# Inner lines first in the convolutions, statistics in 9 of 12 units, and the last two slabs added by VectorE

### What does this kernel compute?

```python
x = x + _L0_conv_ref(_gn(x), ...)   # 1x1 conv to q, k, v, depthwise 3x3 conv, attention over channels, 3x3 conv out
x = x + _L1_conv_ref(_gn(x))
...
def _L1_conv_ref(feature):          # G = 16 groups, K = 3
    gram = jnp.einsum('bgjcl,bgjdl->bgjcd', motif, motif)
    ...
    nn_idx = jnp.argmin(d2, axis=-1)
    ...
    term = jnp.floor(motif * motif_nn * c_max[..., None, None] / Cg)
    out_ser = motif * batch_mask + term
    ...
    for k in range(K * K):
        ki, kj = (k // K, k % K)
        out = out.at[:, :, :, ki:ki + Hm, kj:kj + Wm].add(ser2[:, :, :, k])
```

### What was edited?

Three parts. In both convolutions TensorE multiplies lines 1 and 2 ahead of lines 0 and 3, with a count on the semaphore after each half; the inner half waits for `side` to be copied out of the bank (`s_made`, `o_s`), the outer half for the outer bank to be read (`y_made`, `o_a`), and the folded output weights are made in the order 1, 2, 0, 3. The statistics of the next image take 9 of the 12 units of a chunk. In the terms the old rows of the last two slabs are loaded into `done_rows` on SyncE's queue at shift 7; VectorE adds the sums in PSUM to them in halves of 8 rows, and SyncE stores each half plainly.

```diff
+        LINES = (1, 2, 0, 3)
...
-                sp.wait_ge(outs, m + 1)
+                sp.wait_ge(outs, 2 * m + 2)
...
                 nc.vector.tensor_tensor(td[:, s, 1], side[:, s, 0], side[:, s, 1], ALU.subtract).then_inc(d_made, 1)
                 dve.wait_ge(d_made, n + 1)
                 dve.wait_ge(t_made, n + 1)
+                dve.wait_ge(conv_done, 2 * n + 2)
                 if n >= 2:
                     dve.wait_ge(qk_hi, n - 1)
                     dve.wait_ge(qk_lo, n - 1)
...
-            for i in range(4):
+            for r, i in enumerate(LINES):
                 taps = slice(3 * i, 3 * i + 3)
-                dve.wait_ge(att_act, 3 + 3 * i + 1)
+                dve.wait_ge(att_act, 3 + 3 * r + 1)
                 nc.vector.tensor_tensor(wfb[0:C, taps, :], taps_of(wide[i])[0:C], wfa[0:C, taps, :], ALU.subtract
                                         ).then_inc(wf_split, 1)
-                dve.wait_ge(att_act, 3 + 3 * i + 3)
+                dve.wait_ge(att_act, 3 + 3 * r + 3)
...
-                dve.wait_ge(outs, n + 1)
+                dve.wait_ge(outs, 2 * n + 2)
...
-                    act.wait_ge(conv_done, 2 * (u - SLOTS) + 2)
+                    act.wait_ge(conv_done, 4 * (u - SLOTS) + 4)
...
-                act.wait_ge(conv_done, n + 1)
+                act.wait_ge(conv_done, 2 * n + 1)
...
-            for i in range(4):
+            for r, i in enumerate(LINES):
                 taps = slice(3 * i, 3 * i + 3)
-                act.wait_ge(att_pe, 4 + i)
+                act.wait_ge(att_pe, 4 + r)
...
-                act.wait_ge(outs, n + 1)
+                act.wait_ge(outs, 2 * n + 1)
...
-            def conv(out, u, slot, j, wa, wb, wc, ready=None):
-
-                for i in range(4):
+            def conv(out, u, slot, j, lines, wa, wb, wc, ready=None):
+
+                for i in lines:
...
+            INNER, OUTER = (1, 2), (0, 3)
...
-                if n >= 2:
-                    pe.wait_ge(y_made, n - 1)
                 bank = ps[n % 2]
                 out = lambda i: bank[:, PLACE[i][0], C2 * PLACE[i][1]:C2 * PLACE[i][1] + C2]
-                conv(out, n // 2, n // 2 % SLOTS, n % 2, k["wa"], k["wb"], k["wc"]).then_inc(conv_done, 1)
+                for lines, free in ((INNER, s_made), (OUTER, y_made)):
+                    if n >= 2:
+                        pe.wait_ge(free, n - 1)
+                    conv(out, n // 2, n // 2 % SLOTS, n % 2, lines, k["wa"], k["wb"], k["wc"]).then_inc(conv_done, 1)
...
-            for i in range(4):
+            for i in LINES:
...
+                r = LINES.index(i)
+                pe.wait_ge(att_act, 3 + 3 * (r + 1))
+                pe.wait_ge(wf_split, 2 * (r + 1))
+
+            for lines in (INNER, OUTER):
+                for j in range(2):
+                    last = conv(at(0, j), ORDER[0], slot_out[0], j, lines, wfa, wfb, wfc,
+                                ready=weights_in if j == 0 else None)
+                last.then_inc(outs, 1)
             for n in range(1, UNITS):
-                if n >= 2:
-                    pe.wait_ge(o_a, n - 1)
-                    pe.wait_ge(o_s, n - 1)
                 if n >= SLOTS:
                     m = n - SLOTS
                     pe.wait_ge(parts_in[(UNITS + m) % 3], reloads_seen(m) + 16 * RELOADS)
-                for j in range(2):
-                    last = conv(at(n, j), ORDER[n], slot_out[n], j, wfa, wfb, wfc)
-                last.then_inc(outs, 1)
+                for lines, free in ((INNER, o_s), (OUTER, o_a)):
+                    if n >= 2:
+                        pe.wait_ge(free, n - 1)
+                    for j in range(2):
+                        last = conv(at(n, j), ORDER[n], slot_out[n], j, lines, wfa, wfb, wfc)
+                    last.then_inc(outs, 1)
...
+    SHARES = 9
...
-                q, first = u // PER_CHUNK, GN * (u % PER_CHUNK) // PER_CHUNK
-                if x_after is not None:
+                q, at = divmod(u, PER_CHUNK)
+                if x_after is not None and at < SHARES:
                     if u % PER_CHUNK == 0:
                         dve.wait_ge(next_in, 16 * (q + 1))
-                    last = chunk_stats(nc, x_next, 0, k["stats"], q, range(first, GN * (u % PER_CHUNK + 1) // PER_CHUNK))
-                    if u % PER_CHUNK == PER_CHUNK - 1:
+                    last = chunk_stats(nc, x_next, 0, k["stats"], q,
+                                       range(GN * at // SHARES, GN * (at + 1) // SHARES))
+                    if at == SHARES - 1:
                         last.then_inc(next_stats, 1)
...
+        LAST = (N - 2, N - 1)
...
+                if sh == 7 and i in LAST:
+                    sp.wait_ge(stored[i % SLOTS], 16 * (i // SLOTS))
+                    sp.dma_start(done_rows[:, i % SLOTS, :], out_p[:, R * i * C:(R * i + R) * C]).then_inc(last_rows, 16)
+            for i in LAST:
+                for h in range(2):
+                    sp.wait_ge(out_ready, LAST[0] + 2 * (i - LAST[0]) + h + 1)
+                    rows = slice((R * i + R // 2 * h) * C, (R * i + R // 2 * h + R // 2) * C)
+                    sp.dma_start(out_p[:, rows], done_rows[:, i % SLOTS, R // 2 * C * h:R // 2 * C * (h + 1)]
+                                 ).then_inc(last_rows, 16)
+            sp.wait_ge(last_rows, 16 * 3 * len(LAST))
             for j in range(SLOTS):
-                sp.wait_ge(stored[j], 16 * (N // SLOTS))
+                sp.wait_ge(stored[j], 16 * (N // SLOTS - sum(i % SLOTS == j for i in LAST)))
...
-            for i in range(N - 2, N):
-                add_out(i)
...
+            dve.wait_ge(last_rows, 16 * len(LAST))
+            for i in LAST:
+                dve.wait_ge(acc_done, after[i])
+                v = done_rows[:, i % SLOTS, :].rearrange("p (m c) -> p m c", c=BR * C)
+                for h in range(2):
+                    half = slice(R // BR // 2 * h, R // BR // 2 * (h + 1))
+                    nc.vector.tensor_tensor(v[:, half], v[:, half], acc[i % 2][:, half, 0:BR * C], ALU.add
+                                            ).then_inc(out_ready, 1)
...
-            finish(N - 2)
-            finish(N - 1)
```

More of the change, by code:

```diff
@@ L986, in weights_in @@
             def weights_in(i):
-                pe.wait_ge(att_act, 3 + 3 * (i + 1))
-                pe.wait_ge(wf_split, 2 * (i + 1))
-            for j in range(2):
-                last = conv(at(0, j), ORDER[0], slot_out[0], j, wfa, wfb, wfc, ready=weights_in if j == 0 else None)
-            last.then_inc(outs, 1)
+                r = LINES.index(i)
[6 more added lines that the diff above has]
+                last.then_inc(outs, 1)
             for n in range(1, UNITS):
-                if n >= 2:
-                    pe.wait_ge(o_a, n - 1)
-                    pe.wait_ge(o_s, n - 1)
                 if n >= SLOTS:
@@ L1472, in motif_terms @@
         acc = [ctx.enter_context(nc.psum_tensor(f"acc{s}_{b}", [P, R // BR, 512], F32)) for s in range(2)]
-        (own, scaled, indexed, edged, prod_v, prod_p, rm_done, rnd_done, over_done, acc_done, out_ready) = (
+        (own, scaled, indexed, edged, prod_v, prod_p, rm_done, rnd_done, over_done, acc_done, out_ready, last_rows) = (
             sem(n) for n in ("t_dve", "scaled", "indexed", "edged", "prod_v", "prod_p", "rm_done",
-                             "rnd_done", "over_done", "acc_done", "out_ready"))
+                             "rnd_done", "over_done", "acc_done", "out_ready", "last_rows"))
         stored, near_in, near2_in, fc_in = ([sem(f"{n}{j}_") for j in range(SLOTS)]
```

### What does the profiler show before the change?

How to read it: one execution, slowest core, us unless ns; L and a number is a source line. 1 busy time by engine, 2 the same in 40 slices (tenths; PEclk the granted TensorE clock), 3 DMA queues, 4 the chain that set the end, 5 groups by cost and what they waited for, 6 DMA issues and landing times. The chain is left out here.

```text
span 1577.1 us, 33962 instructions
## 1 busy us (share of the span) xinstructions
PE 1338.1 (85%) x13569; PEld 1079.0 (68%) x13569; DVE 1144.1 (73%) x1903; ACT 879.2 (56%) x950; POOL 680.3 (43%) x680
## 2 busy tenths in 40 slices
PE   0799999996988699999767887889978986999996
PEld 0699887985987355555356777888968983555553
DVE  8577675468864699999645565663786856999995
ACT  1455563212541699999634444542215526999995
POOL 3698892452220335440057566752533303354400
PEclk9999999898999799999969898997989997999998
DMA  6366631792141546453236655423901415464432
GB/s 224 88 209 203 195 90 32 212 273 93 42 168 75 180 123 178 100 142 72 52 101 182 182 155 169 126 62 101 273 5 70 193 62 172 131 178 100 142 72 51
DMA packets 78850, 208.12 MB, mean 132 GB/s; under 512 B 15633, under 2 KB 19827, under 8 KB 76035
## 3 DMA queue, kind: packets, MB, share of 16 engines
q1 hardware_dynamic: 64228, 153.09, 31.5%
q0 software_dynamic: 7296, 40.08, 9.9%
q10 hardware_dynamic: 7168, 12.78, 3.0%
HBM read 89.39 MB, written 67.04 MB: 99 GB/s over the span
## 5 line engine op out<-in xcount | busy, mean ns | idle before, releaser
L1663 PE MATMUL acc<-rnd,ident 128*128 128x376 f32 x1152 | 391.6, 483 | 24.7 <-ACT rnd L1642 24.7
L886 PE MATMUL ps_a<-wa,xa 128*128 128x192 f16 x1536 | 305.3, 251 | 12.7 <-DVE y_s L615 12.5
L1663 PEld LDWEIGHTS acc<-rnd,ident 128*128 128x128 f32 x1152 | 216.5, 192 | 145.3 <-ACT rnd L1642 26.0
L886 PE MATMUL ps_a<-wb,xb 128*128 128x192 f16 x1536 | 303.7, 250 | 0.0
L1510 DVE TENSOR_TENSOR prod<-fc,near 128x1504 f32<-128x1504 f32 x144 | 247.3, 1717 | 33.1 <-DMA near<-f_planes,index 17.4
L1637 ACT ACTIVATE rnd_m<-prod,plus_round,scale 128x1504 f32<-128x1504 f32 x144 | 235.8, 1637 | 61.6 <-DVE prod L1510 51.0
L549 POOL TENSOR_TENSOR vt<-z 96x256 f32<-96x256 f32 x248 | 256.6, 1055 | 18.7 <-ACT z L790 18.6
L1611 DVE SCALAR_TENSOR_TENSOR over<-prod,scale,rnd 128x1504 bf16<-128x1504 f32 x144 | 255.5, 1777 | 0.0
L1555 POOL DMA_INDIRECT near<-f_planes,index x56 | 159.0, 2840 | 209.8 <-DVE prod L1510 201.8
L1642 ACT ACTIVATE rnd<-rnd_m,minus_round 128x1504 f32<-128x1504 f32 x144 | 223.2, 1550 | 4.8
L886 PEld LDWEIGHTS ps_a<-wa,xa 128*128 128x128 f16 x1536 | 154.1, 100 | 19.7 <-issue 18.2
(11 more groups left out here) (304 smaller groups left out, 2390.3 us busy)
## 6 DMA issues: line engine op xcount, KB each, us to landing
xb<-xa ACTq DMA_DIRECT2D x64, 195.0 KB, 2.7
f_planes<-img SPq DMA_DIRECT2D x8, 1536.0 KB, 14.0
fc<-f_planes SPq DMA_DIRECT2D x16, 768.0 KB, 5.5
out<-done_rows POOLq DMA_DIRECT2D x16, 768.0 KB, 8.2
v_a<-xa SPq DMA_DIRECT2D x40, 260.0 KB, 2.7
v_b<-xb SPq DMA_DIRECT2D x40, 260.0 KB, 3.2
xa<-v_a SPq DMA_DIRECT2D x40, 260.0 KB, 4.9
xb<-v_b SPq DMA_DIRECT2D x40, 260.0 KB, 5.5
```

The costliest lines, as they stand in the source:

```text
L886: mm = lambda a, w, first, end: nc.tensor.matmul(out(i), a, w, start=first, stop=end)
L1663: nc.tensor.matmul(o(m), k["ident"][:, :], rnd[:, n % RNDS, BR * m:BR * m + BR, :], start=False, stop=False, skip_group_check=True)
```

### How long did it take before?

| what | value |
|---|---|
| time, median of 3 runs | 1575.14 us (1575.06 to 1578.28) |
| the profiled execution's own time | 1579.09 us |
| its span | 1577.1 us |
| TensorE busy | 1338.1 us (85%) |
| VectorE busy | 1144.1 us (73%) |
| ScalarE busy | 879.2 us (56%) |
| GpSimd busy | 680.3 us (43%) |
| mean granted TensorE clock | 0.934 |
| idle before the first product of a qk line, all pairs | 12.7 us, 12.5 us of it until VectorE's `y_s` was made |
| statistics of the next image (L90) | 112 instructions in the profile, median 250 ns, from 400.9 to 484.8 us |

### What did the forecast say?

Each touched stage was taken as bound by something else: the last slab's tail, waits for y, image rows or x chunks. 9 - 2 + 7 + 1 + 5 = 20 us, from 1575.1 to 1555 us, between 1546 and 1567 us.

### Faster or slower?

| | before | after |
|---|---|---|
| median | 1575.1 us (1566.9 to 1578.3, 4 runs) | 1521.07 us (1515.68 to 1521.57, 4 runs) |
| span of the profiled execution | 1577.1 us | 1519.0 us |

A forecast was written before the change was run, and what follows sets the result against it.

The forecast's parts named there:

- The end of the terms: Tail of the last slab in both images: halves added by VectorE and stored plainly end about 4.5 us sooner each, 9 us.
- products held up by the loads of old rows: Terms of both images: old-row loads ahead of the last two small moves make products late, costing 1 us per image, 2 us.
- The qk convolution of image 0: TensorE's 8.4 us of idling for VectorE's y nearly all goes with inner lines first: 7 us gained.
- The qk convolution of image 1: TensorE waits 40.9 us for image rows from DRAM, so its gain is mostly waited away again: 1 us gained.
- The Gram stage of image 0: Statistics ending three units sooner start the load of the next chunk of x some 6 us sooner: 5 us gained.
- The output convolutions: Output convolutions of the kernel: they don't wait, so the new order gives nothing there.

### Why was the prediction wrong?

The direction was right, and the time was missed by 34 us, mainly because one step failed: the gain in image 1's qk convolution, put at 1 us, was 26.6 us between the traces. There TensorE waits for image rows from DRAM, and this wait was taken for a limit of the supply, while it was the end of a loop that runs through TensorE itself. A few words first. In a qk convolution TensorE multiplies four lines; ScalarE copies the two inner ones out of PSUM into `side` (the side copy), and VectorE makes y of that copy and the two outer lines. Turning is TensorE's transposing of image rows. Step by step:

- **The end of the terms (forecast: 4.5 us in each image, less 1 us for products held up by the loads of old rows).** The mechanism held and the size was too small. From the start of the last product to the end it took 22.4 and 23.1 us before and 15.4 us after in both images, 7.0 and 7.7 us less. The landing of the last half was put at 4.5 us from a 768 KB load; the plain stores of 384 KB landed in 2.4 us, where the accumulating stores of 768 KB had a median of 8.2 us. The sum was off as well: from TensorE's end at 1564.7 us, two additions of 0.9 us and a landing of 4.5 us end at 1571.0 us, 6.1 us ahead of the 1577.1 us of the span and not 4.5. The products were hardly held up: the loads of old rows landed in 4.6 us, VectorE idled 33.2 us in all ahead of products for their rows where it had idled 33.0 us, and the last product to TensorE's end stayed at 10.6 us. With the terms alone changed the kernel took 1558.9 us against 1570.9 us.

- **The qk convolution of image 0 (forecast: 7 us, as TensorE's wait for y goes).** The wait went, from 8.4 us between 60 and 220 us to nothing in the list, and the stage still gained only 1.5 us. In the same stretch 7.2 us of waits for ScalarE's normed rows z and 2 us for a DMA came instead. So this step failed too, and by some 5 us it offset what the others gave too little. Five kernels with the old order, that of before among them, took 215.2 to 216.4 us here and three with the new one 214.4 to 214.9 us, so the gain is nearer to 1 us. GpSimd is busy 143 of those 160 us both before and after, and ScalarE waits 29 us for its sums in both, so GpSimd's load is the likely limit; this was read from the traces and not tried.

- **The qk convolution of image 1 (forecast: 1 us, because "what TensorE gains there is mostly waited away again").** This is the step that failed most, and what it left out is the main cause of the measured outcome: the stage went from 271.5 to 244.9 us, 26.6 of the 58.1 us between the traces. The wait for image rows (50.6 us over the stage) was read as a fixed supply that a faster TensorE only meets sooner. It was the end of a loop on which TensorE lies: the load is issued by SyncE behind the spreading of low parts, that waits for VectorE, which works behind y, which needs the side copy, which needs TensorE, which waits for the rows. One round took 17.1 us for two units of four rows, and 14.8 us after the change; the new order let the side copy start 2.81 us sooner after the turning of the rows in most rounds (4.98 to 2.17 us). With this order alone, and nothing else of the change, the stage took 244.8 us and the kernel was 1.8% faster (1546.2 against 1573.4 us); with the whole change but the side copy held to the end of the convolution it was back at 271.1 us and the kernel took 1546.0 us. Loading the rows two units further ahead in the kernel before brought the stage to 218.3 us, with no wait for rows among TensorE's in it, so the supply was never short.

- **What made the loop's gain large.** Half a convolution explains 1.16 us of the 2.81 us. The other 1.65 us are TensorE's clock. In the kernel before, behind a gap of 3.8 us, the granted clock was 0.66 up to the side copy, the transposes took 1.08 us and the matmuls came 0.16 us apart; in the changed kernel, behind one of 2.3 us, it was 1.00, they took 0.64 us and came 0.083 us apart. With zero products in the gap of the kernel before the way from turning to side copy fell from 4.98 to 3.33 us and the stage to 254.3 us, by added work alone. The changed kernel doesn't win this in every round: in three of ten the clock still fell (to 0.62 behind a gap of 2.19 us), and the way took 2.8 to 3.3 us. The prediction had no term for the clock.

- **The Gram stage of image 0 (forecast: 5 us).** About right: 112.7 to 105.4 us. VectorE's wait for the next chunk fell from 8.5 to 4.5 us and TensorE's for the evictions from 8.1 to 3.2 us over the stage. Five other kernels of this study that kept 12 shares took 110.4 to 113.4 us, and one more with 9 took 106.3 us, so the new shares are worth about 6 us by the traces. They were not run alone.

- **The output convolutions (forecast: nothing).** Right, although the traces show 4.0 and 4.8 us less with their weight folds: with this order alone the kernel was at a ratio of 1.0007 (0.9985 to 1.0029). What differs there is mostly the clock of the execution, as the same old fold took 24.8 us at a granted clock of 0.66 and 18.3 us at 1.00.

Summed by the traces, 26.6 us from image 1's loop, 14.7 us from the ends of the terms and some 6 us from the statistics make 47 of the 54 us between the medians, whose interval is 47 to 61 us. By runs it is less complete: the qk order alone gave 27 us and the terms alone 12 us between medians, the output order nothing, which leaves some 15 us for the statistics, which were never run alone, and for what the parts do together. How that splits is not shown.

The sign that could have been read ahead of time stood in the trace of before: in this stage the DMA engines were at a share of 0.57 to 0.58 and 173 GB/s in its middle, while they reached 0.75 and 229 GB/s in the output convolution of image 0:

```profile
860.00:894.00 34.00, 26.53 (x274) 25.78 (x272) 18.76 (x28) 15.09 (x25) 22.44 (x25) 0.90 0.58 173
```

```profile
287.10:379.60 92.50, 77.20 (x1744) 76.22 (x1741) 62.93 (x246) 16.95 (x33) 44.90 (x66) 0.96 0.75 229
```

A load of image rows took 4.0 us from issue to landing there (median of 14), of rounds of 17.1 us. What came ahead of its issue was the larger part, and the issue has a releaser of its own: in the same stretch SyncE's queue waited 43.1 us for VectorE's low parts.

### What carries over to other kernels?

Before a wait for a DMA is called a supply limit, follow the issue of that DMA back: what does its queue issue ahead of it, and what do those wait for? If the way leads back to the engine that waits, a microsecond saved on the way counts once a round, and loads issued further ahead can break the loop altogether (here 53 us less in the stage, and 60 us in the kernel in its one run, with none of the three parts of the change). And a gap that recurs on TensorE costs more than its length if the clock drops behind it, as behind the 3.8 us here: look at the granted clock of the stretch behind it too.

### What did the runs show of the hardware?

- A plain store of 384 KB from SyncE's queue at the end of the terms landed in 2.3 to 2.5 us; the accumulating stores of 768 KB from GpSimd's queue took 6.5 to 12.5 us, median 8.2 us. Size, queue and accumulation differ at once here, and no run takes them apart. By the Trainium skill, DMA: Bandwidth & Descriptors, section SWDGE vs HWDGE vs iDMA, accumulating during a DMA is tied to GpSimd while plain transfers can go from SyncE; the trace shows both kinds so placed.
- Adding 140 useless matmuls to a kernel made it 1.1% faster (ratio 0.9889, 0.9833 to 0.9945). With them in a gap that recurs, the granted clock of the stage was 0.96 and not 0.89, and behind a filled gap 1.00 (2.4 GHz) and not 0.66.
- Identical instructions for the weight fold took 24.8 us in one execution and 18.3 us in another, at a granted clock of 0.66 and 1.00. A stretch of some 20 us like this one can't be judged from one trace.
